# Two-layer FiLM attention block in fp32 on one core: who makes the normalised tiles in the tail, and in which order the split products are summed

## The chip, the cores and the metric

The kernel runs on one core of a Trainium2 chip. Its engines work side by side, each through its own queue in program order, and wait for each other through semaphores: PE (TensorE, matrix products), DVE (VectorE), ACT (ScalarE), POOL (GpSimd) and SP, which here only issues DMAs. The metric is the device time of one execution in microseconds (us), lower is better.

## The reference, cut to what matters

There are 4 sequences of 512 tokens with 256 features and 16 heads of 16 features. Layer 0 is softmax attention, layer 1 is linear attention; both end in a FiLM block:

```
# layer 0                                    # layer 1
xn = layernorm(x)*w + b                      xn = layernorm(x)*scale + bias
q, k, v = xn@Wq+bq, xn@Wk+bk, xn@Wv+bv       q, k, v = ...   (k masked with -inf, v with 0)
y = softmax(q k^T + mask) v                  attn = softmax_tokens(k)^T v ; y = softmax_features(q) attn
e = silu(emb)@emb_w + emb_b -> scale, shift  (the same)
h = layernorm(y)*(1+scale) + shift
x = x + silu(h)@out_w + out_b                x = x + silu(h)@film_out_W + film_out_b
```

All of it is fp32 and has to be accurate. The kernel gets fp32 accuracy from PE's faster fp32r form by splitting: each operand is kept as hi plus lo, and a product is summed from the three terms hi*hi, hi*lo and lo*hi.

## The kernel before, in words

Tokens lie on partitions in 4 tiles of 128 (TT = 4); features are cut into KC = 2 halves of 128. A batch's layer 0 attention is a loop of 16 steps `k`, each with 4 places. In each place PE computes one 128x512 product for the row maxima (`m_ps`, L1242), reduced by DVE (L994), and one score product (`s_ps`, L1254), exponentiated by ACT (L687); `y_ps` (L1270) sums the weighted values. The maxima run 6 heads ahead.

All other work of a batch is cut into named pieces that the table PLACES sets between these: `ln_*`/`ls_*` (layer norm statistics on DVE), `z_a`, `z_b`, `z_c` (the four normalised tiles `zn`, L659 on ACT), `film_a`/`film_c` (PE transposes `zn` into two halves of features, L1092; ACT makes from each half u = scaled value and t = tanh of it, L627; DVE makes (t+1)*u, which is silu, L870), `hi_a`/`hi_c` (ACT makes the hi part `at_hi`, L632; the lo part `at_lo` is a subtraction, by POOL L531 in the loop and by DVE L875 in the tail), `out_a`/`out_c` (the output product, L1069), `z1t`, `qv`, `k1`, `k1t`, `q1t`, `attn`, `y1` (layer 1's attention). While one batch is in its attention loop, the layer 1 pieces of the batch before it fill the gaps.

Behind the loop of the last batch nothing is left to fill with: `tail(b)` walks the remaining pieces (LAST_ONLY) one after the other. I call the three parts of it that repeat a pattern stage a (layer norm of layer 0's result, FiLM, `out_a`), stage b (layer norm, `z1t`, the products `qv` and `k1`) and stage c (layer norm of layer 1's result, FiLM, `out_c`, store). In the tail the inverse root is made by `newton_fused` on DVE (L483 to L487). POOL has two pieces there: it adds the output bias to the residual `x_res`, for layer 0 at `z_a` (L519, waiting for the statistics and the residual's DMA) and for layer 1 at `z_b` (L525, waiting for all four tiles).

`split_product` (L1064 on) issues the terms of a product by half of the features: hi*hi, hi*lo, lo*hi of half 0, then of half 1, and a bias product (L1072) last. Ahead of the first product on new data, PE waits for both hi and both lo halves.

## Time and profile before

| what | us |
|---|---|
| median of 3 runs (501.98 to 507.79) | 505.84 |
| the profiled execution | 503.57 |
| its span, first to last instruction | 501.8 |
| busy: PE / DVE / ACT / POOL | 417.8 / 336.0 / 274.0 / 97.1 |
| last instruction of the loop's attention sum on PE, start | 424.91 |
| tail: from there to the end of the span | 76.9 |

The span has three parts: a start of some 50 us (weights, first projection), the loop up to 425 us in which PE is busy over nine tenths of the time, and the tail, a chain with one engine at work at a time. A row of the timeline reads: start, length, engine, line of the kernel, operation, what it writes and reads; in brackets how long the engine had been idle and who released it. PE's granted clock is printed as a share of 2.4 GHz, so 0.50 is its lower level of 1.2 GHz.

### The profile page before, as it was taken

Reading aid. Unit: us, or ns where it says so; the run is one execution under the profiler, and the core shown is the slowest. Engines: PE = TensorE matmul, PEld = TensorE weight load, DVE = VectorE, ACT = ScalarE, POOL = GpSimd, SP = SyncE. Lnnn points to the kernel's source line nnn. Section 1 sums busy time; section 2 is a strip of 40 time slices with the busy share of each in tenths; the row PEclk is TensorE's granted clock in tenths of the full one; section 3 lists DMA queues with packets and bytes.
Section 4 is the critical chain, followed back from the end, with each engine's and each line's share of the span. In section 5 each row is a group of like instructions: output and inputs, shape, how many; then the busy total and the mean of one; then the engine's idle time right before and its main releaser. Section 6 shows DMA issues by size and latency. Waiting matters only on the chain.

```text
span 501.8 us, 6379 instructions
## 1 busy us (share of the span) xinstructions
PE 417.8 (83%) x2033; PEld 249.0 (50%) x2033; DVE 336.0 (67%) x776; ACT 274.0 (55%) x510; POOL 97.1 (19%) x220
## 2 busy tenths in 40 slices
PE   3858989998998999979989999799899968237834
PEld 0624645343554666635556756355456634135723
DVE  5488779486778877756888777568777431553443
ACT  3310667363677748565677485757566765312521
POOL 6971100000052300030433000303230022101000
PEclk9765899998989999959989999799999979565876
DMA  7642300402230022113300220113000001100001
GB/s 230 219 132 87 119 2 3 150 24 86 87 105 1 1 90 84 46 41 106 129 3 1 87 85 28 61 67 126 1 3 0 4 1 42 63 0 1 0 1 42
DMA packets 22329, 29.56 MB, mean 59 GB/s; under 512 B 3404, under 2 KB 12436, under 8 KB 22296
## 3 DMA queue, kind: packets, MB, share of 16 engines
q1 hardware_dynamic: 21030, 28.11, 17.1%
q10 hardware_dynamic: 1074, 1.05, 0.6%
q8 instruction: 16, 0.26, 0.2%
q14 instruction: 17, 0.14, 0.1%
q0 software_dynamic: 192, 0.01, 0.0%
HBM read 9.75 MB, written 2.10 MB: 24 GB/s over the span
## 4 chain that ended last, share of the span: by engine, by line
PE 62%; DVE 18%; ACT 11%; issue 5%; POOL 3%; DMA 1%; DVEq 0%; ACTq 0%
PE w_ps L1069 16%; PE m_ps L1242 13%; PE y_ps L1270 11%; PE s_ps L1254 8%; DVE negmax L994 5%; PE w_ps L1092 4%; DVE stats_last L747 2%; ACT zn L659 2%; PE m_ps L1069 2%; PE w_ps L1210 1%; ACT probs L687 1%; ACT k_sb L627 1%; PE w_ps L1202 1%; ACT x_in L659 1%; PE w_ps L1184 1%
## 5 line engine op out<-in xcount | busy, mean ns | idle before, releaser
L994 DVE TENSOR_REDUCE negmax<-m_ps 128x1 f32<-128x512 f32 x256 | 170.2, 683 | 74.3 <-PE m_ps L1242 73.6
L687 ACT ACTIVATE probs<-s_ps 128x512 f32<-128x512 f32 x256 | 147.6, 597 | 120.5 <-PE s_ps L1254 119.8
L1242 PE MATMUL m_ps<-k_stack,q_stack 96*128 96x512 f32 x256 | 125.2, 498 | 14.1 <-DVE negmax L994 10.6
L1254 PE MATMUL s_ps<-q_stack,k_stack 98*128 98x512 f32 x256 | 106.3, 420 | 3.3 <-ACT probs L687 3.3
L1242 PEld LDWEIGHTS m_ps<-k_stack,q_stack 96*128 96x128 f32 x256 | 52.0, 204 | 91.1 <-DVE negmax L994 61.9
L1270 PE MATMUL y_ps<-probs,v_aug 128*32 128x512 f32 x512 | 73.6, 643 | 0.0
L1254 PEld LDWEIGHTS s_ps<-q_stack,k_stack 98*128 98x128 f32 x256 | 50.3, 198 | 15.8 <-ACT probs L687 9.2
L464 POOL TENSOR_TENSOR newton_last<-rstd_last 128x4 f32<-128x4 f32 x27 | 5.3, 198 | 247.7 <-DVE rstd_last L763 246.3
L1092 PE MATMUL w_ps<-ident,zn 128*128 128x128 f32 x88 | 22.2, 360 | 24.5 <-ACT zn L659 24.1
L1069 PE MATMUL w_ps<-w_hi,at_hi 128*128 128x256 f32 (+1 forms) x78 | 26.6, 341 | 7.0 <-DVE at_lo L875 4.2
L1092 PEld LDWEIGHTS w_ps<-ident,zn 128*128 128x128 f32 x88 | 13.7, 174 | 33.4 <-issue 26.0
L1069 PE MATMUL w_ps<-w_lo,at_hi 128*128 128x256 f32 (+1 forms) x78 | 25.9, 333 | 0.0
L1069 PE MATMUL w_ps<-w_hi,at_lo 128*128 128x256 f32 (+1 forms) x78 | 25.9, 331 | 0.0
L1270 PEld LDWEIGHTS y_ps<-probs,v_aug 128*32 128x32 f32 x512 | 10.4, 110 | 23.6 <-issue 22.3
L531 POOL TENSOR_TENSOR at_lo<-k_sb,at_hi 128x512 fp32r<-128x512 f32 x12 | 15.2, 1275 | 32.7 <-ACT at_hi L632 32.7
L1069 PEld LDWEIGHTS w_ps<-w_hi,at_hi 128*128 128x128 f32 x78 | 15.5, 198 | 10.9 <-issue 8.4
L608 ACT ACTIVATE qk_hi<-w_ps,bias_cols 128x512 fp32r<-128x512 f32 x15 | 10.3, 685 | 15.5 <-PE w_ps L1069 15.5
L870 DVE SCALAR_TENSOR_TENSOR k_sb<-k_sb,film_u 128x512 f32<-128x512 f32 x8 | 7.3, 914 | 16.6 <-ACT k_sb L627 16.6
L659 ACT ACTIVATE zn<-yk,shift_last,rstd_last 128x256 f32<-128x256 f32 x16 | 8.3, 588 | 15.5 <-DVE shift_last L487 10.5
L1069 PEld LDWEIGHTS w_ps<-w_lo,at_hi 128*128 128x128 f32 x78 | 15.6, 200 | 1.5
L1069 PEld LDWEIGHTS w_ps<-w_hi,at_lo 128*128 128x128 f32 x78 | 15.5, 199 | 1.2
L842 DVE SCALAR_TENSOR_TENSOR qk_lo<-w_ps,bias_cols,qk_hi 128x512 fp32r<-128x512 f32 x15 | 11.2, 744 | 7.2 <-ACT qk_hi L608 7.2
(249 smaller groups left out, 679.0 us busy)
## 6 DMA issues: line engine op xcount, KB each, us to landing
q_stack<-qk_hi SPq DMA_DIRECT2D x32, 128.0 KB
q_stack<-qk_lo SPq DMA_DIRECT2D x32, 128.0 KB
k_stack<-qk_hi SPq DMA_DIRECT2D x32, 128.0 KB
k_stack<-qk_lo SPq DMA_DIRECT2D x32, 128.0 KB
x_res<-in_x SPq DMA_DIRECT2D x4, 512.0 KB, 3.7
out<-x_res SPq DMA_DIRECT2D x4, 512.0 KB, 3.0
x_in<-in_x SPq DMA_DIRECT2D x3, 512.0 KB, 3.7
embw<-in_L_cond_emb_w SPq DMA_DIRECT2D x1, 1024.0 KB, 7.6
```

Of the source, the lines that this page charges most:

```text
L531: pool.tensor_tensor(at_lo[:, n, :], film_h[:, n, :], at_hi[:, n, :].bitcast(F32), ALU.subtract).then_inc(S[f + "_lo"], 1)
L608: act.activation(qk_hi[:, i, mc, :], w_now[:, :], ACT.Identity, bias=bias_cols[:, 2 * i + mc:2 * i + mc + 1]).then_inc(S["qk_hi"], 1)
L659: act.activation(dst[:, i, :], src[:, i, :], ACT.Identity, scale=t["y"][:, i:i + 1], bias=t["shift"][:, i:i + 1]).then_inc(S[f"z_{which}"], 1)
L687: act.activation(probs[:, k % 2, j, :], s_ps[j % 2][:, :], ACT.Exp).then_inc(S["exp"], 1)
L747: dve.bn_stats(t["stats"][:, i, :], src[:, i, :]).then_inc(s, 1)
L842: dve.scalar_tensor_tensor(qk_lo[:, i, mc, :], w_now[:, :], bias_cols[:, 2 * i + mc:2 * i + mc + 1], qk_hi[:, i, mc, :].bitcast(F32), ALU. ...
L994: dve.tensor_reduce(negmax[:, g % 2, TT * j + t:TT * j + t + 1], m_ps[M_BANK[TT * h + t]][:, :], AX.X, ALU.max, negate=True).then_inc(S["m ...
L1069: ins = pe.matmul(dst, lhs[a](c), rhs[b2](c), start=(i == 0), stop=(i == len(terms) - 1 and bias is None))
L1092: ins = pe.transpose(dst[:, P * t:P * t + P], blocks_of(src, t, c), ident[:, :])
L1242: pe.matmul(m_ps[M_BANK[TT * h + t]][:, :], qs[g][0:ROWS_SCORE, j, P * t:P * t + P], ks[g][0:ROWS_SCORE, j, :], start=True, stop=True).the ...
L1254: pe.matmul(s_ps[j % 2][:, :], ks[g][0:ROWS_SHIFTED, j, P * c:P * c + P], qs[g][0:ROWS_SHIFTED, j, :], start=True, stop=True).then_inc(S[" ...
L1270: pe.matmul(y_ps[0][M_HEAD * j:M_HEAD * j + M_HEAD, :], v_aug[:, c, v:v + M_HEAD], probs[:, k % 2, j, :], start=(c == 0), stop=(c == TT - ...
```

## The change

Four edits. (1) Tail only: the tiles `zn` of `z_a`, `z_b`, `z_c` are made by DVE with a tensor_scalar of two per-partition scalars, instead of by ACT; DVE's small copies for `z_a` and its mask conversion for `z_b` now stand behind the tiles. (2) Tail only: FiLM's u is made by DVE from PSUM; ACT waits for it ahead of each tanh, and DVE makes both silu halves after the second u. (3) Tail only: POOL's first bias addition also waits for all four tiles of `z_a`. (4) Everywhere: a product's bias comes first, then all terms with the hi data, then those with the lo data, and the first product on new data waits for one half at a time. Also, `y1` is evacuated with one 128x512 operation for a pair of tiles instead of two of 128x256.

```diff
 # POOL, z_a
+                    if in_tail:
+                        pool.wait_ge(S["z_a"], at("z_a", b, TT))
                     pool.tensor_tensor(x_res[:, :, :], x_res[:, :, :],
                                        outb[:, 0:1, :].broadcast_to([P, TT, D]), ALU.add)\
 # ACT, film
                     for which, func, dst in (("_u", ACT.Identity, film_u[n][:, :]), ("_t", ACT.Tanh, film_h[:, n, :])):
+                        if in_tail and which == "_u":
+                            act.wait_ge(S[f + "_u"], at(f + "_u", b, n + 1))
+                            continue
 # ACT, tiles
-                elif name in ("z_a", "z_b", "z_c", "z_next"):
+                elif name in ("z_a", "z_b", "z_c", "z_next") and not in_tail:
 # DVE, tiles
+                    if in_tail:
+                        dve.wait_ge(S[f"newton_{which}"], at(f"newton_{which}", b, NEWTON))
+                        for i in (2 * n, 2 * n + 1):
+                            dve.tensor_scalar(dst[:, i, :], src[:, i, :], t["y"][:, i:i + 1], t["shift"][:, i:i + 1],
+                                              ALU.mult, ALU.add).then_inc(S[f"z_{which}"], 1)
 # DVE, film
+                    if in_tail:
+                        dve.wait_ge(S[f + "_mm"], at(f + "_mm", b, n + 1))
+                        if n == 0 and layer == 0:
+                            dve.wait_ge(S["film_now"], at("film_now", b, 2))
+                        dve.tensor_scalar(film_u[n][:, :], w_now[:, :], film_now[:, layer, 0, n:n + 1],
+                                          film_now[:, layer, 1, n:n + 1], ALU.mult, ALU.add).then_inc(S[f + "_u"], 1)
+                    for c in ((n,) if not in_tail else (0, 1) if n == 1 else ()):
+                        if in_tail:
+                            dve.wait_ge(S[f + "_u"], at(f + "_u", b, c + 1))
+                        dve.wait_ge(S[f + "_t"], at(f + "_t", b, c + 1))
+                        dve.scalar_tensor_tensor(film_h[:, c, :], film_h[:, c, :], 1.0, film_u[c][:, :],
+                                                 ALU.add, ALU.mult).then_inc(S[f + "_h"], 1)
 # DVE, y1: two 128x256 operations become one 128x512
 # PE
-            def split_product(dst, lhs, rhs, bias=None):
-                terms = [(a, c, b2) for c in range(KC) for a, b2 in ((0, 0), (0, 1), (1, 0))]
-                for i, (a, c, b2) in enumerate(terms):
-                    ins = pe.matmul(dst, lhs[a](c), rhs[b2](c), start=(i == 0),
-                                    stop=(i == len(terms) - 1 and bias is None))
-                if bias is not None:
-                    ins = pe.matmul(dst, ones_two[:, :], bias_two[:, bias], start=False, stop=True)
+            def split_products(parts, arrived=None):
+                for part, (dst, data, weight, data_is_lhs, bias) in enumerate(parts):
+                    if bias is not None:
+                        pe.matmul(dst, ones_two[:, :], bias_two[:, bias], start=True, stop=False)
+                    for low in (0, 1):
+                        for c in range(KC):
+                            if arrived is not None and part == 0:
+                                name, b = arrived
+                                pe.wait_ge(S[name + ("_hi", "_lo")[low]], at(name + ("_hi", "_lo")[low], b, c + 1))
+                            for of_weight in range(2 - low):
+                                a, w = data[low](c), weight[of_weight](c)
+                                ins = pe.matmul(dst, a if data_is_lhs else w, w if data_is_lhs else a, ...)
```

Where the instructions move: first DVE in the tail's stage a, from the last small operation of the layer norm to the lo halves. Before (`k_sb` is the buffer of tanh and silu, `yt_sb` that of the second u):

```order
L487 TENSOR_TENSOR shift_last<-nmean_last,rstd_last 128x4
L828 COPY film_now<-film_s 128x2x2
L828 COPY film_now<-film_t 128x2x2
L830 COPY own_now<-own_key 128x4
L870 SCALAR_TENSOR_TENSOR k_sb<-k_sb,film_u 128x512
L870 SCALAR_TENSOR_TENSOR k_sb<-k_sb,yt_sb 128x512
L875 TENSOR_TENSOR at_lo<-k_sb,at_hi 128x512 x2
```

With the change:

```order
L487 TENSOR_TENSOR shift_last<-nmean_last,rstd_last 128x4
L839 TENSOR_SCALAR zn<-y,rstd_last,shift_last 128x256 x4
L844 COPY film_now<-film_s 128x2x2
L844 COPY film_now<-film_t 128x2x2
L846 COPY own_now<-own_key 128x4
L890 TENSOR_SCALAR film_u<-w_ps,film_now 128x512
L890 TENSOR_SCALAR yt_sb<-m_ps,film_now 128x512
L896 SCALAR_TENSOR_TENSOR k_sb<-k_sb,film_u 128x512
L896 SCALAR_TENSOR_TENSOR k_sb<-k_sb,yt_sb 128x512
L901 TENSOR_TENSOR at_lo<-k_sb,at_hi 128x512 x2
```

Six operations are new between the layer norm and silu, and the three copies stand behind the tiles; ACT loses the same six.

Second, PE at the first output product of stage a, with its waits (`fa_hi` and `fa_lo` count the hi and lo halves). Before:

```order
L1069 MATMUL m_ps<-w_hi,at_hi 128x256 [waits fa_lo,fa_hi,m_red]
L1069 MATMUL m_ps<-w_lo,at_hi 128x256
L1069 MATMUL m_ps<-w_hi,at_lo 128x256
L1069 MATMUL m_ps<-w_hi,at_hi 128x256
L1069 MATMUL m_ps<-w_lo,at_hi 128x256
L1069 MATMUL m_ps<-w_hi,at_lo 128x256
```

With the change:

```order
L1102 MATMUL m_ps<-w_hi,at_hi 128x256 [waits fa_hi,m_red]
L1102 MATMUL m_ps<-w_lo,at_hi 128x256
L1102 MATMUL m_ps<-w_hi,at_hi 128x256 [waits fa_hi]
L1102 MATMUL m_ps<-w_lo,at_hi 128x256
L1102 MATMUL m_ps<-w_hi,at_lo 128x256 [waits fa_lo] x2
```

The number of matmuls is the same; one wait for everything has become four, one ahead of each pair of hi terms and one ahead of each lo term, and both lo terms now stand last.

## Rows read from the trace of the kernel before

**Rows 1.** The page, part 1: busy us, share of the span, instructions.

```profile
PE 417.8 (83%) x2033; PEld 249.0 (50%) x2033; DVE 336.0 (67%) x776; ACT 274.0 (55%) x510; POOL 97.1 (19%) x220
```

**Rows 2.** Windows: busy us of PE, PEld, DVE, ACT, POOL; clock; DMA share; GB/s.

```profile
200.00:300.00 100.00, 92.90 (x492) 58.14 (x494) 75.45 (x172) 65.04 (x122) 20.06 (x58) 0.93 0.19 62
...
442.00:445.60 3.60, 3.48 (x16) 3.51 (x17) 0.54 (x1) 0.00 (x0) 0.00 (x0) 0.50 0.00 0
...
457.10:462.80 5.70, 5.64 (x13) 4.46 (x14) 0.85 (x2) 0.47 (x1) 0.00 (x0) 0.50 0.01 3
...
492.60:496.80 4.20, 4.14 (x19) 4.18 (x20) 0.69 (x1) 0.00 (x0) 0.00 (x0) 0.50 0.00 0
```

**Rows 3.** Timeline of the tail's first normalisation (start, us, engine, line; wait in brackets).

```profile
430.26 2.34 POOL L519 TENSOR_TENSOR x_res<-x_res,outb 128x1024 f32<-128x1024 f32 x1 [11.87 <-DVE rstd_last L763]
...
430.42 2.20 DVE L484 TENSOR_TENSOR newton_last<-newton_last,nhalf_last 128x4 f32<-128x4 f32 x1
...
433.12 0.17 DVE L484 TENSOR_TENSOR newton_last<-newton_last,nhalf_last 128x4 f32<-128x4 f32 x1
...
434.44 2.07 ACT L659 ACTIVATE zn<-y,shift_last,rstd_last 128x256 f32<-128x256 f32 x4 [8.30 <-DVE shift_last L487]
...
435.18 1.86 PE L1092 MATMUL w_ps<-ident,zn 128*128 128x128 f32 x4 [8.27 <-ACT zn L659]
...
436.83 1.06 PE L1092 MATMUL m_ps<-ident,zn 128*128 128x128 f32 x4
...
439.08 0.78 ACT L627 ACTIVATE k_sb<-m_ps,film_now 128x512 f32<-128x512 f32 x1
...
440.50 1.47 DVE L875 TENSOR_TENSOR at_lo<-k_sb,at_hi 128x512 fp32r<-128x512 f32 x2
...
442.12 0.55 PE L1069 MATMUL m_ps<-w_hi,at_hi 128*128 128x256 f32 x1 [4.23 <-DVE at_lo L875]
...
443.33 0.41 PE L1069 MATMUL m_ps<-w_hi,at_lo 128*128 128x256 f32 x1
...
446.58 0.28 PE L1069 MATMUL s_ps<-w_hi,at_lo 128*128 128x256 f32 x1
```

**Rows 4.** Timeline of the tail's second normalisation.

```profile
452.20 2.08 ACT L659 ACTIVATE zn<-x_res,shift_last,rstd_last 128x256 f32<-128x256 f32 x4 [10.95 <-DVE shift_last L487]
...
454.41 2.34 POOL L525 TENSOR_TENSOR x_res<-x_res,outb 128x1024 f32<-128x1024 f32 x1 [21.81 <-ACT zn L659]
...
454.84 0.60 ACT L635 ACTIVATE at_hi<-s_ps 128x512 fp32r<-128x512 f32 x1 [0.57 <-PE s_ps L1092]
...
455.47 0.69 DVE L884 TENSOR_TENSOR at_lo<-s_ps,at_hi 128x512 fp32r<-128x512 f32 x1 [2.97 <-ACT at_hi L635]
...
455.69 0.60 ACT L635 ACTIVATE at_hi<-w_ps 128x512 fp32r<-128x512 f32 x1 [0.26 <-PE w_ps L1092]
...
456.32 0.69 DVE L884 TENSOR_TENSOR at_lo<-w_ps,at_hi 128x512 fp32r<-128x512 f32 x1 [0.16 <-ACT at_hi L635]
...
457.16 0.77 PE L1069 MATMUL w_ps<-w_hi,at_hi 128*128 128x512 f32 x1 [1.50 <-DVE at_lo L884]
```

**Rows 5.** Groups by line, DVE, shapes apart: busy us, mean ns, idle before.

```profile
L870 DVE SCALAR_TENSOR_TENSOR k_sb<-k_sb,yt_sb 128x512 f32<-128x512 f32 x8 | 5.5, 692 | 4.6 <-ACT k_sb L627 4.6
...
L889 DVE SCALAR_TENSOR_TENSOR k_sb<-w_ps,bias_cols,hide 128x512 f32<-128x512 f32 x7 | 5.2, 742 | 1.2 <-PE w_ps L1069 1.2
...
L833 DVE TENSOR_SCALAR hide<-hide 128x512 f32<-128x512 int32 x4 | 1.7, 416 | 0.0
```

**Rows 6.** Timeline of the start, batch 0's first projection.

```profile
14.01 1.08 ACT L600 ACTIVATE zt_hi<-w_ps 128x512 fp32r<-128x512 f32 x2 [0.42 <-PE w_ps L1092]
...
16.43 0.77 PE L1069 MATMUL w_ps<-zt_hi,w_hi 128*128 128x512 f32 x1 [0.88 <-DVE zt_lo L837]
```

**Rows 7.** Waits of PE in the steady part, 60 to 425 us.

```profile
PE w_ps L1069 <- POOL at_lo L531: 0.6, 1, 0.6
```

**Rows 8.** Timeline of PE: two score matmuls, each behind a wait.

```profile
421.71 0.63 PE L1254 MATMUL s_ps<-q_stack,k_stack 98*128 98x512 f32 x2
```

More of the change, by code:

```diff
@@ L1125, in piece @@
                         pe.wait_ge(bias_set, 5)
-                    for t in (2 * n, 2 * n + 1):
-                        ins = split_product(w_now[:, D * (t % 2):D * (t % 2) + D], tokens(zt_hi, zt_lo, t),
-                                            weights(V0), bias=slice(0, D))
-                    ins.then_inc(S["v_mm"], 1)
+                    split_products([(w_now[:, D * (t % 2):D * (t % 2) + D], tokens(zt_hi, zt_lo, t), weights(V0),
+                                     True, slice(0, D)) for t in (2 * n, 2 * n + 1)]).then_inc(S["v_mm"], 1)
                     give("v_set", b, 2 * n + 2)
```

57 lines of the change are left out of this document (23 added, 34 removed).

## The prediction

> **What bounds the kernel now.** I read the page first, then the windows, then the chain of waits with the timeline of the tail. On the page PE is busy 417.8 of 501.8 us and no other engine comes near [rows 1]. The windows show where that holds: in the loop PE is busy 92.9 of 100 us at a granted clock of 0.93 [rows 2], and whatever this change makes faster on DVE, ACT or POOL lies beside PE there. Behind 425 us it doesn't hold. The tail is 76.9 us in which one engine hands to the next, so each microsecond taken from a link counts in full until another link is late. So the sum is made link by link in the tail's three stages; times of a stage are given from the end of its fourth tile, called T.
>
> **1. POOL's first addition (stage a).** The addition of 2.34 us starts at 430.26, and the DVE operation on four elements that follows at 430.42 takes 2.20 us; its next turn, at 433.12, takes 0.17 [rows 3]. The other addition, at 454.41, runs beside two DVE operations that read PSUM and take their usual 0.69 [rows 4]. So 2.03 us of the chain are DVE held by POOL. The new wait for the four tiles takes POOL out of that place: **2.0 us gained**. POOL's queue behind it holds only the second addition, released some 18 us later; the first sum is wanted only when `out_a`'s product is evacuated, behind the last of its six matmuls, after T + 5. What it collides with next is silu (edit 3).
>
> **2. The tiles on DVE (stages a, b, c).** Four tiles take ACT 2.07 us [rows 3, 4]. No row shows a tensor_scalar of 128x256 with two column scalars. Bounds: the mask conversion, a tensor_scalar of 512 elements from SBUF, takes 0.42, so 256 elements lie between 0.21 and 0.42 [rows 5]; a column scalar adds 0.05 (0.742 against 0.692) [rows 5]; between tiles I let DVE overlap by 0.08, an estimate a little under ACT's, whose tiles of some 0.6 end four in 2.07. I take 0.33 for one, 0.25 from one to the next, 1.08 for four; the ends are 0.8 (0.26, then 0.18 apart) and 1.64 (0.47, then 0.39 apart). PE transposes one tile in some 0.22 to 0.27 (four in 1.06 with nothing to wait for) [rows 3], so it keeps up. Gain **0.95 us a stage** (0.4 to 1.2), three times. The copies that now stand behind the tiles cost 0.2 us of DVE while PE transposes the last tile until T + 0.53, so they are hidden; so is the mask conversion of stage b (0.42), ahead of a lo half wanted at T + 1.2.
>
> **3. u on DVE (stages a, c).** Before, from T = 436.51: both transposes done at T + 0.53 and T + 1.38, four ACT operations of 0.78, 0.67 apart, the last done at T + 3.35; then silu 0.69, hi 0.63, lo 0.69 in a row, and PE starts at 442.12, T + 5.61 [rows 3]. Now, with 0.75 for u (from PSUM, column scalars, as the 0.742 of [rows 5]): u0 ends at T + 1.3, tanh 0 at T + 2.1, u1 at T + 2.2, tanh 1 at T + 3.0, so ACT gains only 0.35 for its two removed operations, as it now waits for DVE. Silu 0 could start at T + 2.2. POOL's addition starts at T + 0.1 to 0.3 and ends at T + 2.5 to 2.6 in stage a. Whether silu is held by it is not shown by a row of the tail: the held operation of [rows 3] reads both inputs from SBUF, as silu does, the unhindered ones of [rows 4] read one from PSUM. I take the nearer row: held for 0.3 to 0.4 us; the ends are 0 and the 2.3 of a whole addition.
> The Trainium skill, SBUF — State Buffer, section "Who interferes with whom", says that a VectorE instruction with two SBUF inputs, or in a 2-port mode, and a GpSimd instruction block each other until the first has finished. That speaks against the change, which sends silu into POOL's addition. By that rule silu waits for the rest of the addition and no longer, the sum below stands and rival D has no ground; by the rows alone, with a whole addition as the far end, the sum would be 7.9.
> Then silu 0 ends at T + 3.3, silu 1 at T + 3.9, hi 0 at T + 3.95, hi 1 at T + 4.6, lo 0 at T + 4.7, lo 1 at T + 5.3. In stage c, without POOL: 0.2 earlier, T + 5.1.
>
> **4. hi terms first (stages a, c).** PE can start at T + 4.1 and does four of the first six matmuls between the halves (pitch 0.21 at the low clock), the fifth at T + 4.8, the sixth at T + 5.45. Before, the sixth started at 443.33, T + 6.82 [rows 3]. With the earlier tiles that is 1.37 + 0.95 = 2.3 us sooner in stage a, 2.5 in stage c. The other 18 follow at PE's pitch. Here the clock takes some back: PE stood at 0.50 for 3.6, 5.7 and 4.2 us from the first matmul of the three stages before it rose [rows 2], and the last 8 matmuls of stage a ran at a pitch of 0.12 instead of 0.21. If the product now ends before the rise, those 8 cost 0.7 more. So stage a gives **2.0** (1.6 to 2.3) beside edit 1, stage c **2.2** (1.8 to 2.6), in it less than 0.1 for the merged `y1` operation.
>
> **5. Stage b.** T to PE's first matmul was 2.88 us (454.28 to 457.16) for two hi of 0.60 and two lo of 0.69 [rows 4]. Now the bias product goes ahead of the waits, the hi terms of half 0 go at T + 1.3, those of half 1 at T + 2.2, and the lo terms at T + 3.0: of seven matmuls of 0.43, which ended near T + 5.9, the last ends near T + 3.9. At equal clock that is 2.0; if the clock rises no earlier than before, 1.1. I take **1.7**, and 0.95 for the tiles: 2.65.
>
> **6. Start.** PE's first projection began at 16.43, behind both lo halves, while both hi halves were there at 15.1 [rows 6]; PE's small transposes end near 15.55. The four hi matmuls fill the gap: up to 0.85 us, and the chain runs through them to the first maxima. I take **0.6** (0 to 0.85).
>
> **7. Loop.** Number and size of the matmuls are the same. PE waited 0.6 us there for POOL's lo halves [rows 7]; PE is the bound, so I take **0.4** (0 to 0.6). The added waits are satisfied when PE comes to them: two score matmuls, each behind such a wait, take 0.63 together, 0.40 and a pitch of 0.23, as matmuls without one [rows 8]. Cost 0.
>
> **Sum.** 2.0 + 2.0 + 2.65 + 2.2 + 0.6 + 0.4 = 9.85 us. Against the profiled execution's 503.57 that is 493.7. The median of the three runs, 505.84, lies 2.3 above the profiled one; against it it is 496.0. The four executions together average 504.8, so I say 495.0.
>
> **The rivals.**
> A. Forecast: the gains above, 493 to 497. For it: nearly all of it is in a chain where every link is seen. 0.65.
> B. The clock takes more back, and silu is held longer: low ends of every stage, 2.0 + 1.6 + (0.4 + 1.1) + 1.8 - 0.5 = 6.4, so 498.4. For it: the rise came 3.6 to 5.7 us after the first matmul, never at once. 0.18.
> C. The loop gains too: PE reaches its later waits sooner at four products a batch, and the start gives its whole 0.85; 3 us more, 492. Against it: PE's waits in the loop are for maxima and tiles, not for halves [rows 7]. 0.09.
> D. POOL only changes its place: silu of stage a, or the copies ahead of u, is held for a whole addition; edit 1 gives nothing, stage a falls by 2.0 more, the sum is 5.9, 498.9. 0.05.
> E. Slower: in the loop each wait between two matmuls of a product keeps PE from loading the next weights ahead. Place: PE's queue, two more waits for each of five products a batch, 40 in all. Price: the first matmul behind a real wait takes 0.55 and starts 0.14 after its release, against a pitch of 0.21 [rows 3], so 0.33 to 0.48 each, 13 to 19 us against 9.9: 504.8 - 9.9 + 13 = 508, and 514 with the high price. It decides from 0.25 us a wait. Against it: the pair of [rows 8]. 0.03.
>
> **How the numbers follow.** A decides the time, 495.0. The range must hold B, D and most of C and the scatter of the runs (501.98 to 507.79, about 0.6% either way): 490.5 to 500.5. About 1% (5 us) is what a measurement of this kernel can tell from no change. A and C lie beyond it, B and D mostly (1.3% and 1.2%), which with the scatter makes 0.87 faster, 0.11 within 1%, 0.02 slower.
>
> **What would show it.** DVE's operation behind the seed of the inverse root at 0.16 instead of 2.20 in stage a; the four tiles ending 1.1 us after the shift; POOL's first addition starting behind the fourth tile, with silu 0 beginning at its end; PE at the first output product with a gap between second and third, and fourth and fifth matmul; the tail at 68 us instead of 76.9. It would be wrong if the tiles took ACT's time on DVE (0.49 apart), if PE's lo terms came no earlier than T + 5.6, or if the loop from 60 to 425 us grew by more than 1 us.

## The result: 489.7 us against 505.0, and the profile after

| | before | with the change |
|---|---|---|
| median of the runs shown with the result (4 each), us | 505.04 (501.98 to 507.79) | 489.67 (488.71 to 490.32) |
| ratio | | 0.970, 95% interval 0.966 to 0.975 |
| the profiled execution / its span | 503.57 / 501.8 | 488.71 / 487.0 |
| mean granted clock | 0.886 | 0.905 |

The forecast was 495.0 with a range of 490.5 to 500.5. The direction holds; the time lies 5.3 us lower, outside the range.

I cut both traces at the same landmarks: the first score product, the last evacuation of the loop's values (the loop's end), the first tile of stages a, b and c, the exponential of q, and the issue of the store. "Attention" is what lies between the exponential and stage c's first tile. Each kernel was profiled a second time later ("again"). Times in us:

| kernel | start | loop | to a | stage a | stage b | attention | stage c |
|---|---|---|---|---|---|---|---|
| before | 49.87 | 375.67 | 8.90 | 17.76 | 19.10 | 13.67 | 13.48 |
| before, again | 50.01 | 375.65 | 8.90 | 17.77 | 19.13 | 13.68 | 13.47 |
| changed | 48.93 | 373.00 | 6.86 | 16.00 | 14.79 | 12.13 | 11.91 |
| changed, again | 48.73 | 374.64 | 6.86 | 16.02 | 14.79 | 12.14 | 11.90 |
| gain, first pair | 0.94 | 2.67 | 2.04 | 1.76 | 4.31 | 1.54 | 1.57 |
| gain, second pair | 1.28 | 1.01 | 2.04 | 1.75 | 4.34 | 1.54 | 1.57 |
| forecast | 0.6 | 0.4 | 2.0 | 2.0 | 2.65 | 0 | 2.2 |

The tail repeats to 0.03 us from one execution of a program to the next. Stage b, with the attention behind it, is where most of the unexpected gain lies.

The page of the changed kernel, part 1, against [rows 1]:

```profile
PE 410.8 (84%) x2033; PEld 245.6 (50%) x2033; DVE 342.7 (70%) x784; ACT 265.0 (54%) x494; POOL 97.4 (20%) x220
```

The same 2033 matmuls keep PE busy 7 us less, though no matmul went away: that is already a sign of the clock. The windows (columns as in [rows 2]) are a stretch of the loop, and the products of stages a, b (two rows) and c:

```profile
200.00:300.00 100.00, 93.10 (x495) 58.05 (x493) 76.37 (x171) 66.19 (x123) 20.08 (x58) 0.93 0.19 62
434.00:438.60 4.60, 4.55 (x19) 4.30 (x20) 2.06 (x4) 0.63 (x1) 0.00 (x0) 0.50 0.00 0
447.20:449.00 1.80, 1.80 (x6) 1.44 (x5) 1.38 (x2) 0.73 (x2) 1.53 (x1) 0.51 0.00 0
449.00:457.60 8.60, 8.59 (x37) 6.59 (x36) 4.74 (x10) 3.70 (x9) 0.00 (x0) 1.00 0.01 2
476.90:482.90 6.00, 5.91 (x24) 5.34 (x24) 2.08 (x5) 0.63 (x1) 0.00 (x0) 0.50 0.00 0
```

Stage b's product ran at 0.50 (1.2 GHz) for 5.7 us before [rows 2] and for 1.8 us now, then at 1.00 (2.4 GHz) to its end. In stages a and c it is the other way round: the lower clock held for 3.6 and 4.2 us of the products before [rows 2], and for 4.6 us and the whole 6.0 us now.

The timeline of stage a, which answers to [rows 3]:

```profile
428.13 0.16 DVE L484 TENSOR_TENSOR newton_last<-newton_last,nhalf_last 128x4 f32<-128x4 f32 x1
...
428.79 1.38 DVE L839 TENSOR_SCALAR zn<-y,rstd_last,shift_last 128x256 f32<-128x256 f32 x4
...
430.34 2.35 POOL L522 TENSOR_TENSOR x_res<-x_res,outb 128x1024 f32<-128x1024 f32 x1 [15.28 <-DVE zn L839]
...
430.74 0.81 DVE L890 TENSOR_SCALAR film_u<-w_ps,film_now 128x512 f32<-128x512 f32 x1 [0.35 <-PE w_ps L1124]
...
432.55 0.69 DVE L896 SCALAR_TENSOR_TENSOR k_sb<-k_sb,film_u 128x512 f32<-128x512 f32 x1
...
434.05 0.55 PE L1102 MATMUL m_ps<-w_hi,at_hi 128*128 128x256 f32 x1 [2.49 <-ACT at_hi L639]
...
434.40 0.42 PE L1102 MATMUL m_ps<-w_lo,at_hi 128*128 128x256 f32 x1
...
434.79 0.58 PE L1102 MATMUL m_ps<-w_hi,at_hi 128*128 128x256 f32 x1
...
435.38 0.71 PE L1102 MATMUL m_ps<-w_hi,at_lo 128*128 128x256 f32 x2
...
439.06 0.40 PE L1102 MATMUL s_ps<-w_hi,at_lo 128*128 128x256 f32 x2
```

L484 is back at 0.16. The four tiles take 1.38 us (T, the end of the fourth, is 430.17). POOL comes behind the fourth, and silu starts 0.14 us before POOL's end, unhindered at 0.69. PE starts at T + 3.88; the third matmul starts 0.39 us behind the second where others follow at 0.21, which is the gap that was forecast there.

The timeline of stage b, against [rows 4]:

```profile
444.79 1.38 DVE L839 TENSOR_SCALAR zn<-x_res,rstd_last,shift_last 128x256 f32<-128x256 f32 x4
...
446.49 1.06 PE L1124 MATMUL w_ps<-ident,zn 128*128 128x128 f32 x4
...
447.20 0.78 PE L1094 MATMUL w_ps<-bias_two,ones_two 128*128 128x512 f32 x1
...
447.37 0.69 DVE L910 TENSOR_TENSOR at_lo<-s_ps,at_hi 128x512 fp32r<-128x512 f32 x1 [0.86 <-ACT at_hi L642]
...
447.78 0.63 PE L1102 MATMUL w_ps<-w_hi,at_hi 128*128 128x512 f32 x1
...
448.22 0.69 DVE L910 TENSOR_TENSOR at_lo<-w_ps,at_hi 128x512 fp32r<-128x512 f32 x1 [0.16 <-ACT at_hi L642]
...
449.25 0.63 PE L1102 MATMUL w_ps<-w_hi,at_lo 128*128 128x512 f32 x2
```

PE goes from the transposes straight into the bias product and the hi terms; the 1.5 us in which it stood before [rows 4] are gone. Behind stage b, the attention's first 16 matmuls, timeline before and after:

```profile
473.63 3.35 PE L1184 MATMUL m_ps<-yk,v_sb 128*128 128x128 f32 x16
```

```profile
461.71 2.02 PE L1201 MATMUL m_ps<-yk,v_sb 128*128 128x128 f32 x16
```

The change does not touch them. Before, the clock had fallen again there:

```profile
473.20:476.60 3.40, 3.40 (x19) 3.40 (x18) 1.12 (x2) 1.37 (x3) 0.00 (x0) 0.51 0.00 0
```

(the windows of the second execution of the kernel before; the first has 0.51 there too). So 1.3 of the attention's 1.54 us is the clock alone.

### The profile page after: what moved, and what is told of

The parts are those of the page before. It is cut to its first block, busy times and chain, and to the rows that moved or that the text cites. A ratio compares the mean times of both kernels' runs of the same rounds, so it can differ in the third digit from the quotient of the medians.

```text
span 487.0 us, 6375 instructions
## 1 busy us (share of the span) xinstructions
PE 410.8 (84%) x2033; PEld 245.6 (50%) x2033; DVE 342.7 (70%) x784; ACT 265.0 (54%) x494; POOL 97.4 (20%) x220
## 4 chain that ended last, share of the span: by engine, by line
PE 65%; DVE 16%; ACT 10%; issue 5%; POOL 3%; DMA 1%; ACTq 0%; DVEq 0%
PE w_ps L1102 16%; PE m_ps L1259 13%; PE y_ps L1287 11%; PE s_ps L1271 9%; DVE negmax L1019 5%; PE w_ps L1124 4%; DVE stats_last L754 2%; PE m_ps L1102 2%; ACT probs L694 2%; ACT zn L666 1%; PE w_ps L1227 1%; ACT k_sb L634 1%; PE w_ps L1219 1%; ACT x_in L666 1%; PE w_ps L1212 1%
## 5 line engine op out<-in xcount | busy, mean ns | idle before, releaser
L1102 PE MATMUL w_ps<-w_hi,at_hi 128*128 128x256 f32 (+1 forms) x78 | 25.1, 335 | 2.5 <-ACT at_hi L639 2.5
L1102 PE MATMUL w_ps<-w_lo,at_hi 128*128 128x256 f32 (+1 forms) x78 | 24.6, 329 | 0.0
L634 ACT ACTIVATE k_sb<-w_ps,film_now 128x512 f32<-128x512 f32 x15 | 11.6, 777 | 21.2 <-PE w_ps L1124 12.0
L1102 PE MATMUL w_ps<-w_hi,at_lo 128*128 128x256 f32 (+1 forms) x78 | 19.4, 329 | 0.0
L551 POOL MEMSET k_stack<- 32x2048 f32 (+1 forms) x8 | 14.6, 1820 | 0.5
```

The costliest lines, as they stand in the source:

```text
L551: pool.memset(rows.bitcast(F32), value).then_inc(stack_set, 1)
L634: act.activation(dst, w_now[:, :], func, scale=film_now[:, layer, 0, n:n + 1], bias=film_now[:, layer, 1, n:n + 1]).then_inc(S[f + which], 1)
L1102: ins = pe.matmul(dst, a if data_is_lhs else w, w if data_is_lhs else a, start=(low == 0 and c == 0 and of_weight == 0 and bias is None), ...
```

## The experiments

The theory I started with: 4 to 5 us of the gain are the granted clock, which moved because the order of the terms takes PE's pause out of stage b. The rival: the gain is work that starts earlier, and I had mis-sized it. All variants were profiled once and timed 4 to 10 times, tiles_plain once. The table has them, with the landmarks of the table above; the ratio is to the kernel before on the same chip:

| kernel | median | ratio (95%) | start | loop | to a | a | b | attention | c |
|---|---|---|---|---|---|---|---|---|---|
| order_only | 495.04 | 0.983 (0.978 to 0.988) | 49.97 | 374.61 | 8.90 | 17.13 | 15.31 | 12.14 | 12.46 |
| rest_only | 497.76 | 0.989 (0.985 to 0.993) | 49.30 | 374.43 | 6.85 | 16.70 | 18.60 | 13.74 | 13.03 |
| order_in_tail | 491.66 | 0.977 (0.973 to 0.982) | 50.54 | 374.38 | 6.86 | 16.02 | 14.81 | 12.13 | 11.90 |
| tiles_on_act | 493.96 | 0.981 (0.974 to 0.987) | 48.91 | 372.43 | 6.86 | 16.22 | 16.42 | 12.13 | 12.60 |
| bridge_b | 500.10 | 0.995 (0.993 to 0.997) | 49.16 | 377.92 | 8.91 | 17.78 | 17.59 | 12.14 | 13.31 |
| gap_b | 494.00 | 0.982 (0.978 to 0.986) | 50.48 | 374.92 | 6.86 | 16.18 | 17.43 | 12.13 | 11.01 |
| pool_only | 500.69 | 0.995 (0.992 to 0.998) | 49.66 | 375.65 | 6.86 | 18.48 | 18.16 | 12.13 | 13.64 |
| y1_as_before | 491.03 | 0.977 (0.973 to 0.981) | 50.28 | 374.68 | 6.85 | 16.02 | 14.79 | 12.15 | 11.90 |
| loop_one_wait | 492.68 | 0.979 (0.973 to 0.985) | 49.31 | 374.95 | 6.85 | 16.00 | 14.78 | 12.14 | 11.90 |
| u_on_act | 490.81 | 0.975 (0.970 to 0.980) | 50.55 | 374.83 | 6.86 | 16.26 | 14.81 | 12.14 | 12.08 |
| bridge_ac | 487.66 | 0.969 (0.964 to 0.975) | 48.69 | 373.32 | 6.85 | 16.14 | 14.85 | 12.14 | 10.03 |
| keep_busy | 489.27 | 0.972 (0.967 to 0.977) | 48.85 | 373.78 | 6.86 | 16.10 | 14.92 | 12.14 | 10.03 |
| bridge_c | 488.36 | 0.970 (0.967 to 0.973) | 49.01 | 374.76 | 6.86 | 16.13 | 14.86 | 12.14 | 10.02 |
| tiles_plain | 489.43 (one run) | | 49.00 | 375.02 | 6.85 | 16.00 | 14.79 | 12.13 | 10.54 |

**order_only and rest_only** split the change in two: the kernel before with edit 4 alone, and the changed kernel with the old `split_product` and its one wait.

> The kernel before with edit 4 alone (bias first, hi terms, waits for halves), everywhere. Theory 1, that this order also keeps PE busy from the transposes on, so that its clock rises early in stage b and does not fall in the attention behind it: start 0.9 us, loop 1 to 2.7, stage a 1.2, stage b 3.6, attention 1.5, stage c 1: 9 to 11 us less than before, 494 to 496; in the trace PE's clock in stage b rises within 2.5 us of the first product. Theory 2, that the early clock comes from the tail's other edits (tiles on DVE shorten the gap): the trace keeps 5.7 us at 0.50 there, and the gain is 5 to 6, 499.

> The changed kernel with the old order of the terms and the old waits for both halves: POOL's wait, the tiles and u on DVE and the merged y1 operation remain. Theory 1: 2.0 for POOL, three times 0.7 for the tiles, 0.1 for u, so 4.3 us less than before, 500.7; start as before. Theory 2: stage b at the early clock here too, 8 to 9 us less, 496.

Measured: the gains of 1.7% and 1.1% add to 2.8%; the whole change has 3.0%. The order alone has stage b at 15.31 and the attention at 12.14; the rest alone leaves them at 18.60 and 13.74. So 3.8 of stage b's 4.3 us, and the attention's 1.5, come with the order of the terms here. In order_only's trace the clock rose 1.4 us into stage b's product, as its first theory had it. The tail of rest_only is 4.0 us shorter than the kernel before's (4.3 expected); its median is 5.7 lower, with loop and start 1.8 shorter. pool_only, below, shows that the order is not the only way to these gains.

**order_in_tail**: the changed kernel with the old order in the start and the loop.

```
+ tail_now = [False]           # set to True at the head of tail(b)
  def split_products(parts, arrived=None):
+     if not tail_now[0]:      # old order, one wait for both halves, bias last
```

> The changed kernel with the new order in the tail alone; start and loop have the old one. If the loop's 2.7 us come from the order: 489.7 + 0.9 + 2.7 = 493.3. If they come from where PE's clock happened to dip in the loop: only the start's 0.9 is lost, 490.6.

Measured: 491.66. The tail is the changed kernel's to 0.02 us. The loop at 374.38 is not longer than the changed kernel's second execution (374.64), so the loop's length doesn't separate the two. The start is of a longer form that comes up again under y1_as_before.

**tiles_on_act**: edit 1 undone, all else changed.

> The changed kernel with the normalised tiles back on ACT. By the rows of the two traces four tiles take 1.38 us on DVE and 2.07 on ACT: 3 x 0.7 = 2.1 us lost, 491.8. If the longer gap also costs PE its clock in stage b: 4 to 6 us lost, 494 to 496.

Measured: 493.96. Stages a, b and c lose 0.2, 1.6 and 0.7, together 2.5 us, in place of 3 x 0.69. The same 0.7 on the path is worth 0.2 in one stage and 1.6 in another, because the clock adds to it or takes it back. The median is 4.3 above the changed kernel's 489.67, inside the 4 to 6 us of the second expectation, but the trace doesn't show that much: the profiled execution (490.66) is 2.0 above the changed kernel's (488.71), which is the tail's 2.5 less a loop 0.6 shorter. The other three runs (492.55 to 496.52) have no trace.

Stage b of this variant is, instruction for instruction, that of order_only: tiles on ACT, new order, no pause. Windows of the product, cut at the rise of the clock, in order_only and then here:

```profile
453.70:455.10 1.40, 1.40 (x5) 1.14 (x4) 1.05 (x2) 0.75 (x2) 1.40 (x1) 0.50 0.00 0
455.10:459.00 3.90, 3.90 (x18) 3.12 (x17) 2.47 (x5) 0.47 (x1) 0.11 (x1) 1.00 0.02 4
```

```profile
447.50:451.40 3.90, 3.90 (x11) 3.10 (x10) 1.38 (x2) 1.22 (x3) 1.50 (x1) 0.50 0.02 4
451.40:455.00 3.60, 3.60 (x17) 2.87 (x17) 3.19 (x6) 0.00 (x0) 0.00 (x0) 1.00 0.00 0
```

The clock rose 3.9 us into the product here and 1.4 us into it in order_only, and the stage took 16.42 against 15.31. So the same work without a pause can differ by 1.1 us with what came before it.

**pool_only**: the kernel before with edit 3 alone.

```
+ if in_tail:
+     pool.wait_ge(S["z_a"], at("z_a", b, TT))
```

> The kernel before with edit 3 alone: POOL's first bias addition waits for the four tiles. Theory: DVE's operation behind the seed of the inverse root takes 0.16 instead of 2.20 us, the tiles of stage a start 2.0 us sooner after the last sum of the loop, and nothing else moves: total 2.0 lower, about 501.8 against 503.8. The loop's program is that of the kernel before to the instruction, so its length from the first scores to the last sum (375.7 us there) shows how far two executions of one loop differ: if it comes at 375.7 within 0.3, the 374.4 of the three variants of the first series is an effect of their programs; if it comes near 374.4, it is scatter. Rival: the addition, put behind the tiles, holds DVE's copies or silu: the second part of stage a grows by up to 2.0 and the total stays.

Measured: 500.69, 1.8 lower (2.0 expected); the tail of the profiled execution is 3.6 shorter. The tiles start 2.04 us sooner. But stage a grows by 0.72, and stage b and the attention shrink by 0.94 and 1.54, though nothing in them has changed. Windows, product of stage a:

```profile
439.90:445.60 5.70, 5.41 (x24) 5.12 (x24) 0.94 (x2) 0.00 (x0) 0.00 (x0) 0.50 0.00 0
```

All 24 matmuls now run at 0.50. In half-microsecond windows the rise comes 20.3 us behind the loop's end in the kernel before, in both its executions, and again 20.3 behind it here, with the product 2 us earlier. The rise did not move with the product. In stage b, with its old order and its pause of 1.5 us, it comes 3.6 us into the product instead of 5.7:

```profile
455.60:459.20 3.60, 3.59 (x9) 2.82 (x10) 0.00 (x0) 0.23 (x1) 0.00 (x0) 0.50 0.02 5
459.20:463.20 4.00, 4.00 (x19) 3.23 (x18) 3.42 (x6) 0.25 (x1) 0.00 (x0) 0.99 0.00 0
```

The loop, the same program, is 375.65 again. So the attention's 1.5 us is tied neither to the order of the terms nor to the pause: of all variants only rest_only still has them to lose (13.74).

**bridge_b**: the kernel before, with three idle-time matmuls in stage b's pause.

```
  elif name == "qv":
+     if n == 0 and in_tail:
+         for _ in range(3):
+             pe.matmul(w_now[:, :], ones_two[:, :], bias_two[:, D:3 * D], start=True, stop=True)
```

> The kernel before, with three idle-time matmuls of 128x512 (two rows of ones against the bias rows, overwritten at once by the real product) put on PE between the transposes of the tail's stage b and the waits of the first `qv` product. Order of the terms, waits, tiles, u and POOL are as before. They add 3 x 0.43 us of PE work where PE stood idle for 1.5 us, and save no work at all. Theory (the clock): stage b and the attention behind it gained 5.8 us because PE no longer pauses ahead of the product, so that its granted clock rises at the product's start instead of 5.7 us into it; then this kernel shows the rise before 460 us on its own time axis, the stretch from the start of stage b's tiles to the softmax of q shrinks from 19.1 us to about 16, the next one to stage c's tiles from 13.7 to about 12.2, and the total falls by 4 to 5 us, to about 499. Rival (the terms): the gain is work that starts earlier; then bridging the gap gives nothing (0 to 0.3 us lost), both stretches stay at 19.1 and 13.7, and the total stays at the kernel before's.

Measured: 500.10, 2.4 lower, by three matmuls that compute nothing (the loop of this profiled execution is 2.3 longer than the kernel before's, in the same program; the tail 3.2 shorter). Timeline and windows of it:

```profile
456.88 1.63 PE L1166 MATMUL w_ps<-bias_two,ones_two 128*128 128x512 f32 x3
...
458.73 0.76 PE L1069 MATMUL w_ps<-w_hi,at_hi 128*128 128x512 f32 x1 [0.22 <-DVE at_lo L884]
```

```profile
456.90:461.10 4.20, 3.98 (x11) 2.70 (x10) 1.38 (x2) 0.71 (x2) 1.46 (x1) 0.50 0.01 4
461.10:464.00 2.90, 2.90 (x14) 2.37 (x13) 1.72 (x4) 0.47 (x1) 0.00 (x0) 1.00 0.00 0
```

The clock rises 2.4 us into the product instead of 5.7. Stage b gains 1.5 (expected 3) and the attention 1.5: a gain by the clock alone is real, but not as large in stage b as the theory had it, and pool_only has 0.9 and 1.5 of the same with the pause left open. The median's 2.4 us is inside 1% of the total; its interval (0.993 to 0.997) leaves out 1.

**gap_b**: the changed kernel with the pause put back.

```
  elif name == "qv":
+     if n == 0 and in_tail:
+         pe.wait_ge(S["z1_hi"], at("z1_hi", b, 2))
+         pe.wait_ge(S["z1_lo"], at("z1_lo", b, 2))
```

> The changed kernel, with one thing put back: ahead of the tail's first `qv` product PE waits for both hi and both lo halves, as before, while the order of the terms stays hi first. Theory (the clock): the pause of some 1.5 us between transposes and product is back, the clock stays at its lower level for some 5 us of the product again, stage b goes from 14.8 to about 18.3 us, the stretch behind it from 12.1 to about 13.5, and the total rises by 4 to 5 us, to about 494.5. Rival (the terms): only the overlap of four hi terms and the bias product with the making of the lo halves is lost, which is the pause itself, 1.5 us, at equal clock: stage b 16.3 us, the stretch behind it 12.1, the total about 491.3.

Measured: 494.00; stage b 17.43, between the two expectations, and the attention stays at 12.13, as the rival had it. The median fits the theory's 494.5 in part by luck: the start of this profiled execution is 1.6 to 1.8 us longer, of the form described under y1_as_before, and stage c gives 0.9 back. Windows of its product:

```profile
452.70:456.20 3.50, 3.49 (x8) 2.79 (x9) 0.00 (x0) 0.13 (x1) 0.00 (x0) 0.50 0.02 5
456.20:460.00 3.80, 3.80 (x18) 3.01 (x16) 3.15 (x6) 0.35 (x1) 0.00 (x0) 0.99 0.00 0
```

The pause of 1.5 us costs 2.64: itself, and 1.1 us because the clock is low for 3.5 us of the product and not for 1.8. The remaining 1.7 us to the old stage b's 19.1 are the tiles (0.7 on the path) and a clock that rose 5.7 us in.

**y1_as_before**: the merged `y1` evacuation undone.

> The changed kernel with `y1` evacuated by two 128x256 operations for a pair of tiles again, everywhere. Theory 1 (the merged operation is worth something in the loop, since two variants whose loop differs from the kernel before's by it alone had loops of 374.4 against 375.7 us): the loop from the first scores to the last sum takes about 374.3 instead of 373.0 us, and the attention part of the tail 0.1 more: total about 491.1. Theory 2 (those 1.3 us are scatter, or dips of the clock that fell elsewhere): the total stays within 0.3 us of the changed kernel's.

Measured: 491.03. Tail and loop (374.68 against 374.64) are the changed kernel's; the start is 1.3 to 1.6 us longer. In kernels with such a start, DVE's first cast of the start runs at 13.5 to 13.8 us instead of 11.7 to 12.0; it occurs with the old order and with the new. Why it comes is open. The merge itself shows nothing.

**loop_one_wait**: new order of terms, but outside the tail one wait for all four halves.

```
  def split_products(parts, arrived=None):
+     if arrived is not None and not tail_now[0]:
+         for level in ("_hi", "_lo"):
+             pe.wait_ge(S[arrived[0] + level], at(arrived[0] + level, arrived[1], KC))
+         arrived = None
```

> The changed kernel, but outside the tail PE waits for all four halves in front of a product on new data, as before; the terms keep the new order (bias, hi terms, lo terms), and the tail is as changed. With the time taken out that PE spends at the lower clock, the loop takes 360.1 to 360.4 us in three kernels that have the old order and 357.3 to 358.8 in those with the new one. Theory 1 (the waits): the loop's gain is that PE no longer stands for the last half (1.1 us of such waits in the trace before, none after) and that the lo halves' makers may be late; then the loop is back at about 359.5 by that measure and the total at about 491.5. Theory 2 (the order of the terms itself, with the bias first): the loop stays at 357.3 to 358.8 and the total at 489.7 to 490.2.

Measured: 492.68. The waits of PE from 60 to 420 us (engine, what it waited for, us, times, longest) have two rows that the changed kernel has not:

```profile
PE w_ps L1108 <- POOL at_lo L534: 0.6, 1, 0.6
PE w_ps L1100 <- DVE at_lo L910: 0.5, 2, 0.2
```

The first is [rows 7]; the second was in the trace before as well, and my sum had left it out. Together they are 1.1 us. But putting them back made the loop (374.95) only 0.3 longer than in the changed kernel's second execution, and 2.0 longer than in its first, so the loop's whole length does not show what they cost.

The full-clock measure of the expectation (a stretch's time less the busy time of PE times 1 minus the granted clock, in half-microsecond windows) does better when the loop is cut by batch. It says nothing in the second batch: 95.5 to 96.9 us with either kind of wait, according to how many dips of the clock it held. The third and fourth batch part the kernels. With one wait for all halves (both executions of the kernel before, pool_only, bridge_b, rest_only, order_in_tail and this one) they take 96.2 to 96.5 and 86.44 to 86.99 us; with a wait for each half (all the others) 94.9 to 95.7 and 85.34 to 86.38. By this measure the first theory is the better one: the single waits cost 0.6 and 1.0 us there, between the kernel before and the changed one. In plain time the fourth batch gained nothing: 89.54 in both executions of the kernel before, 90.00 and 90.01 in the changed one. Here too the clock took it back. The plain gain of the first pair lies in the first two batches (1.2 and 1.6 us), where the kernels differ by one wait of 0.2. Its loop held 34.6 us at the lower clock against 37.5 before (the second pair: 39.6 against 37.5), added up from windows of 1 us. Why the dips fell so is open.

**u_on_act**: edit 2 undone.

> The changed kernel with FiLM's u made by ACT again in the tail (edit 2 undone), all else as changed. Theory: DVE's u saved ACT's queue two operations of 0.67 but made each tanh wait for DVE, so that only some 0.35 us a stage was gained, in two stages: total 0.7 higher, about 490.4; stages a and c, with the time at the lower clock taken out, at 12.9 and 8.2 instead of 12.56 and 7.86 us. Rival: with the tiles now on DVE, ACT is free as the transposes end and its own u loses nothing against a wait for DVE: both stages stay within 0.1 us and so does the total.

Measured: 490.81; stage a 0.24 and stage c 0.18 longer, so u on DVE is worth 0.4 us, not 0.7. In stage a, silu now starts earlier inside POOL's addition (timeline of it):

```profile
433.79 2.34 POOL L522 TENSOR_TENSOR x_res<-x_res,outb 128x1024 f32<-128x1024 f32 x1 [15.28 <-DVE zn L835]
...
435.67 1.01 DVE L882 SCALAR_TENSOR_TENSOR k_sb<-k_sb,film_u 128x512 f32<-128x512 f32 x1 [1.83 <-ACT k_sb L630]
```

It takes 1.01 instead of 0.69 and ends 0.55 us behind POOL's end (436.13), just as the unhindered silu of the changed kernel does (433.24 against 432.69). The Trainium skill, SBUF — State Buffer, section "Who interferes with whom", has a VectorE instruction with two SBUF inputs and a GpSimd instruction that reads SBUF exclude each other: the later one waits until the first has finished. This row agrees (0.32 us more), and the wait is for the rest of the addition only.

**bridge_ac, keep_busy and bridge_c** try to use the clock. `filler` is a matmul of 128x512 on weights into the bank that the next product overwrites.

```
+ def filler(count):
+     for _ in range(count):
+         pe.matmul(w_now[:, :], wh[:, Q1, 0, 0:P], wh[:, Q1:V1 + 1, 0, :], start=True, stop=True)
  # bridge_ac: filler(5) ahead of out_a and out_c's first product; bridge_c: of out_c's alone
  # keep_busy: these, and filler(12), (10), (10) ahead of the tiles' transposes in a, b, c
```

> The changed kernel with five matmuls of 128x512 on weights (results overwritten at once) put on PE in stages a and c, between the transposes and the first output product, where PE stands idle for 2.5 us. At the lower clock they take 5 x 0.43 = 2.1 us, so they end before the first hi half is there. Theory (the clock rises some time after PE became steadily busy): the two output products, which ran at the lower clock for 4.6 us and for their whole 5.9 us in the changed kernel, find the clock up from their second or third microsecond; the time PE loses to the lower clock falls from 3.4 to about 2.2 us in stage a and from 4.05 to about 2.2 in stage c: total about 3 us lower, 486.7. Rival (the rise comes at moments of its own and does not follow what PE does just before): the losses scatter within 2.7 to 4.3 as in the kernels so far and the total stays at 489.7 within 1 us.

> As the kernel with five such matmuls in stages a and c, and besides 12, 10 and 10 of them ahead of the transposes of the normalised tiles in stages a, b and c, where PE is idle for some 6 us each time; at the lower clock they take 0.43 each, 5.2 and 4.3 us, and end before the first tile is there. Theory (steady work raises the clock and keeps it): transposes and products of all three stages run at the full clock, which takes the tail's losses of 3.4 + 1.8 + 4.05 us to about 1 us each at most, and the transposes shrink a little besides: total 6 us lower, about 483.5. Rival 1: the idle microseconds that remain between the filling and the product let the clock fall again, and the total is that of the kernel with the five alone. Rival 2: work that is only filling brings the lower clock on, as in the loop, where PE is busy throughout and still has dips of 3.4 us; the losses then stay near 9 us in the tail and the total near 489.7.

> The changed kernel with five filling matmuls of 128x512 on weights between the transposes and the output product of stage c alone, where they took 1.9 us off the stage (11.9 to 10.0), while in stage a they took nothing (16.00 to 16.14). Theory: stage c 10.0 us, all else as the changed kernel, total 1.9 us below the changed kernel's, about 487.8 on a chip where that takes 489.7. Rival: stage c's gain depended on where the clock stood in that one execution; then the median is within 0.7 us of the changed kernel's.

Measured: stage c falls from 11.9 to 10.0 in all three, stage a by nothing in any. Timeline of PE in bridge_c:

```profile
476.18 2.43 PE L1143 MATMUL w_ps<-w_hi 128*128 128x512 f32 x5
478.91 0.39 PE L1102 MATMUL w_ps<-w_hi,at_hi 128*128 128x256 f32 x1 [0.30 <-ACT at_hi L639]
479.13 0.28 PE L1102 MATMUL w_ps<-w_lo,at_hi 128*128 128x256 f32 x1
```

The product starts at the full clock (0.28 a matmul against 0.41). bridge_c's median of 488.36 lies 1.5 us below the changed kernel's 489.90 on the same chip (ratios 0.970 and 0.972); the intervals overlap, so it is better than the changed kernel by the traces, and not proven so by the times. Its stage a, without a filler, takes 16.13, and bridge_ac's with five takes 16.14: there they gave nothing, against the 1.2 us expected of them. keep_busy adds 32 more fillers and gains nothing more (6 us had been expected): the 12 ahead of stage a took 3.0 us at the full clock, which fell 3 us behind the last of them, just ahead of the transposes, and a second time in the midst of the product.

**before_again and after_again**: the two kernels, unchanged, once more.

> The kernel before, profiled once more. It tells what of a trace belongs to the program and what to one execution. Theory 1 (the lower clock falls where the program's own rhythm puts it): the loop again takes 375.7 us within 0.1, stage b 19.1, the stretch behind it 13.7, and the clock again rises 5.7 us into stage b's product. Theory 2 (it depends on the execution): the loop differs by up to 2 us, and stages b and the attention come at 17.6 to 19.1 and 12.1 to 13.7 us; then 2 to 3 us of the 5.8 that stage b and the attention gained between the two profiled executions are no effect of the change.

> The changed kernel, profiled and timed once more, beside the variant with the filling in stage c. Theory 1: loop 373.0 us, stages a, b and c at 16.0, 14.8 and 11.9 us again, and the first maxima at 28.07. Theory 2: the tail's stages repeat, since five variants showed 16.0 to 16.2, 14.8 and 11.9, but the loop comes at 373.0 to 374.8 and the first maxima at 28.0 or at 29.4 to 29.7, the form of the start in which DVE's first cast runs 1.5 us later. Median 489.7 to 490.5 in either case.

Measured: the second rows of the first table. The tail, its clock included, belongs to the program. The loop does not: it repeats in the kernel before (375.67, 375.65, and 375.65 in pool_only), but bridge_b, which has the same loop, took 377.92, and the changed kernel differs by 1.6 us between its two executions. Windows of the second execution of the kernel before, at [rows 2]'s third row:

```profile
457.20:462.90 5.70, 5.61 (x13) 4.45 (x14) 0.85 (x2) 0.47 (x1) 0.00 (x0) 0.50 0.01 3
```

**tiles_plain**: constants instead of column scalars in the tail's tiles, so the tiles are not the normalised ones.

> The changed kernel with two constants in place of the two column scalars of the tail's tile operations, so that the tiles are not the normalised values; it measures what column scalars cost a tensor_scalar of 128x256 from SBUF. Theory (the step of the sum that put 0.33 us on one tile was short by the price of the scalars): one tile falls from 0.409 us to 0.21 to 0.30, and four from 1.38 us to 0.9 to 1.1, so each stage gains 0.3 to 0.45 us. Rival (the time is that of 256 elements at such a shape): a tile stays at 0.38 to 0.41 us.

Measured: DVE's groups by shape, of it and then of the changed kernel:

```profile
L839 DVE TENSOR_SCALAR zn<-y 128x256 f32<-128x256 f32 x4 | 0.9, 290 | 0.0
```

```profile
L839 DVE TENSOR_SCALAR zn<-y,rstd_last,shift_last 128x256 f32<-128x256 f32 x4 | 1.4, 409 | 0.0
...
L890 DVE TENSOR_SCALAR film_u<-w_ps,film_now 128x512 f32<-128x512 f32 x2 | 1.6, 809 | 0.9 <-PE w_ps L1124 0.9
```

Two column scalars cost 0.12 us a tile, and four tiles fall from 1.38 to 0.90. The expected gain of the stages did not come: a and b stay at 16.00 and 14.79, c falls by 1.4. The rise of the clock in stage a came 17.3 us behind the loop's end instead of 16.8, and the half microsecond was given back.

## Why the prediction was right and wrong, step by step

**1, POOL's addition: right.** 2.04 us against 2.0. Silu wasn't held in the changed kernel, since it started 0.14 us before the addition ended; u_on_act shows that the price I set on a hold was the right kind.

**2, tiles on DVE: the term was mis-sized.** 1.38 us for four instead of 1.08, a gain of 0.69 a stage and not 0.95. I priced a column scalar by one row (0.742 against 0.692) and put the tile near the middle of its bounds; measured, a tile takes 0.41, with 0.32 from one to the next.

**3, u on DVE: too large.** Forecast 0.35 a stage, measured 0.24 and 0.18. One u takes 0.81, not 0.75.

**4, stages a and c: a within its range, c mis-sized.** Stage a 1.76 (1.6 to 2.3 forecast). Stage c 1.57, below its 1.8: of the 0.6 us that it misses the forecast by, 0.26 is the tiles, 0.17 is u, and the rest is the clock, which stood low for all 24 matmuls where I had let it take 0.3. PE's start at T + 3.88 (4.1 forecast) and the sixth matmul at T + 5.43 (5.45) are near what I had worked out. Between fourth and fifth matmul there was no gap: the first lo half was ready at 434.68, before the second hi half (434.74), which PE's third matmul waited for.

**5, stage b: this step failed.** 2.65 forecast, 4.3 measured. The work was as described, but I took the clock as something that could at most cancel a gain ("if the clock rises no earlier than before, 1.1") and priced no earlier rise: 1.8 us at 0.50 instead of 5.7. That the clock moved, and that it is worth this, is shown. That the vanished pause moved it is shown in part. Putting the pause back costs 2.64 us for 1.5 (gap_b) and filling it gives 1.5 (bridge_b); but in pool_only the rise came 2.1 us sooner in the product with the pause in place (0.94 gained), and in tiles_on_act, without a pause, it came as late as 3.9 us in. What sets the moment of the rise, besides the pause, stays open.

**The attention was not in the sum at all:** 1.54 us from the clock, in work that the change doesn't touch. pool_only and bridge_b show it with the old order as well, and gap_b keeps it with the pause put back, so which of the edits brought it can't be said: nearly any shift ahead of it did.

**6, the start: near.** 0.94 and 1.28 in the two pairs against 0.6 (0 to 0.85). Between kernels whose DVE began alike it is less: 0.4 from rest_only (49.30) to the changed kernel (48.93).

**7, the loop: mis-sized.** 2.67 and 1.01 against 0.4 (0 to 0.6). The waits taken away are 1.1 us in two rows, of which I had counted one; with the clock taken out they are worth 1.6 in the third and fourth batch. Where the clock's dips fall moves the loop by as much: the same program took 375.65 and 377.92 (pool_only and bridge_b). So the plain gain is open in its parts; rival C had the sign (faster loop), with later waits as its mechanism, at 0.09.

The rivals: B, with the clock as the one that takes, was the likeliest alternative to me, and what came was its mirror image. D fell with the first step. E fell too: four times the waits between matmuls, and no row of the loop shows a cost. Of the signs I had named, the tail came to 65.7 us from the start of the last value matmul (421.30) instead of 68; none of the signs of being wrong came.

To part work from clock in the tail, I used the full-clock measure of loop_one_wait there too. It is an accounting, not an experiment. Stages a, b and c are then 14.57, 14.90 and 9.96 us before, and 12.56, 12.99 and 7.86 after, and the attention 11.97 and 12.13; the second executions agree to 0.03. By this measure the change's work is worth 2.0 + 1.9 + 2.1 in the stages, 2.0 for POOL, 0.9 in the start and 1.1 in the loop's waits: 10.0 us, against the forecast's 9.85. The clock added 2.4 in stage b and 1.7 in the attention and took 0.2 and 0.5 in a and c: 3.4 us, less 0.2 by which the attention itself grew. With 1.6 us of the loop that this leaves open, it makes the 14.8 of the first pair. The sum was near for the work in part by luck, as its errors went both ways (tiles and u too large, start and waits too small); the clock was in it only as a loss.

## What to carry to other kernels

When a tail's products run partly at the lower clock, price each shift of such a stage in both directions: read from the windows where the clock stood low, and work out what it is worth if that stretch is left out, in untouched work behind it too. A pause of PE just ahead of a product is a lever worth trying: closing one of 1.5 us was worth 2.64 us in the changed kernel (gap_b) and 1.5 in the kernel before (bridge_b), with the attention's 1.5 behind it, which other shifts bring as well. How much it gives depends on where the clock's changes fall, so a single variant doesn't price it. And count all rows of the waits that a change removes, not the largest.

## What the runs showed of the hardware

- The clock's changes in the tail came at the same distances from the loop's end in both executions of a program, to 0.1 us. A product that began sooner did not always bring the rise sooner: with the product of stage a 16.6 us behind the loop's end (before) and 14.6 behind it (pool_only) the rise came 20.3 us behind it; with 12.1 (changed) it came at 16.8, with 11.7 (tiles_plain) at 17.3. A saving of 0.4 to 0.5 us ahead of such a product can therefore be worth nothing (tiles_plain, stages a and b) or more than itself (1.4 us in its stage c).
- The same stage b (tiles on ACT, new order) took 15.31 us in order_only and 16.42 in tiles_on_act, with the rise 1.4 and 3.9 us into its product.
- Matmuls whose results are overwritten went with a sooner rise of the clock in two places: three of two rows took 3.0 us off the tail of the kernel before (bridge_b, stage b and attention; pool_only has 2.5 of this without them), five on weights 1.9 us off stage c. In stage a they changed nothing, neither ahead of the transposes (keep_busy) nor ahead of the product (bridge_ac).
- A column scalar costs DVE about 0.06 us in a tensor_scalar of 128x256 from SBUF (0.409 against 0.290 with two), and u, 512 elements from PSUM with two of them, takes 0.81.
- Silu beside POOL's addition ran 0.32 us longer when it began 0.46 us before the addition's end, and not at all longer when it began 0.14 before it; u, which reads PSUM, took its 0.81 with the addition running beside it (stage a) and without (stage c).
